# Image 1's projection ahead of its variance, and dense zero matmuls ahead of the first convolution tap, in a fused state-space and neighbourhood-attention kernel

## The chip, the cores and the metric

The kernel runs on the 8 cores of one Trainium2 chip. Each core has a tensor engine (PE, with its weight loads shown as PEld), a vector engine (DVE), a scalar engine (ACT), a GpSimd engine (POOL) and an engine that issues transfers (SP). Every engine works through its own list of instructions in order and waits on semaphores. The 16 images are split two to a core, and the cores don't talk to each other. The metric is the device time in microseconds (us) of the slowest core.

## The reference

The input x has 16 images of 96 channels and 32 x 32 positions, in float32. Two residual layers follow each other, each behind a group norm over groups of three channels.

```python
x = x + _L0_conv_ref(_gn(x), ...)      # three branches, then a layer norm and a projection
x = x + _L1_conv_ref(_gn(x), ...)      # neighbourhood attention, three windows

def branch(xi):                         # layer 0, for x and its two mirror images
    h = conv3x3(xi) + conv1_b           # 96 -> 32 channels
    xn = _ln(seq, norm1_w, norm1_b)
    return _mamba(xn, ...) + skip_scale * xn
y = concatenate([y1, y2, y3], axis=2)
y = _ln(y, norm_w, norm_b) @ proj_w.T + proj_b
```

In the first layer `_mamba` is a selective scan over the 1024 positions, with 64 inner channels and 16 states. In the second layer each of the three branches has two heads of 16 channels and windows of 3, 5 and 7 with dilations 1, 2 and 3; softmax over the window, then a projection and the residual.

## The kernel before

Each core holds its two images (0 and 1) in SBUF. The program has three stages. The start-up loads x and the weights, centres the convolution weights over the output channels (so that the mean of the layer norm falls away), normalises x by groups and runs the 3 x 3 convolution as nine matmuls per half image, all three branches at once in 96 rows. Then come the scans: 6 units (2 images x 3 branches) of 8 tiles each, 128 rows (channel and state) by 1024 positions. In each tile PE spreads two inputs over the rows, ACT takes an exponential in PSUM, DVE multiplies and scans, POOL multiplies by the output row, and PE sums over states. The last stage is the attention, 25 pairs (a block of queries, both heads) per image: PE computes scores, DVE adds a bias and takes the maximum, ACT the exponential, DVE the reciprocal, POOL the shares, PE transposes and multiplies by the values.

The order of the work on every engine is written out by hand in `schedule()`: `put` appends items to the lists of all engines (or of those named), `at` hangs items on a tile or pair of the loops, and each engine's code then walks its list and does its part of an item, or nothing. Semaphores make an item wait for another engine's part of it.

Two places matter here.

At the start (line 187) the items come in the order statistics, group mean, centring of taps, turning of taps, group variance, scale, apply. On PE this is: `gmean` (line 959, a 2-column matmul with the group averages), `center_taps` (line 939, nine 32-column matmuls, each two instructions, on the convolution weights `r_conv` that lie in `hs`, and a constant matrix), `gvar` (line 963), then the first four taps (line 979; 8 instructions, since a float32 matmul is two). DVE copies the centred taps to their three mirrored places (`turn_taps`, lines 1449 to 1452), computes the scale (line 1435) and normalises a part of the image (line 1501); ACT normalises the rest. The two loads involved are issued by different engines: the constants by ACT (line 1216), x of image 0 and then the convolution weights by SP (lines 807 and 808).

Between the scans and the attention of image 0 (lines 295 to 303), image 1's output goes through a layer norm over the 96 channels and a projection. The items are `center` (PE line 1109, then a square on ACT), `var2` (PE line 1113 averages the squares; ACT takes logarithm and exponential for the reciprocal root), `proj` (PE line 1116 multiplies the weights, folded with the centring, by `ys`; DVE multiplies the result by the reciprocal root, line 1610). `proj` on PE needs only `ys`, which `out` has written; only its part on DVE needs `var2`. ACT's square has to wait for DVE and POOL to have split the queries and keys of image 0 into three bfloat16 parts (line 788), because the buffer `sq` is in use until then. Matmuls that make image 0's values (`values`, PE line 1144, 32 columns each, in groups of four steps from `values(0, 4)`) are put between these steps as filler. They all go to one PSUM bank, and ACT copies them out by branch (`value`). The scores of image 0 (PE line 1160) wait for 12 transfers that bring the split queries and keys into place (SP line 910).

Small matmul results take turns in six PSUM banks (`fronts`); `bank_of` says which bank an item uses, and an item on PE waits until the item before it in its bank has been read. `center`, `var2` and `proj` of image 1 use banks 0 and 1 (by half image). `y_ps`, the bank of the state sums, is also `fronts[3]`, and `fronts[4]` is half of `dt_ps[1]`, which the scans use and into which the attention's transposes go later.

## Time and profile before

| what | value |
|---|---|
| median of 3 runs | 374.31 us (374.0 to 376.11) |
| the profiled execution | 374.52 us, of it the slowest core's span 372.7 us |
| spans of the 8 cores | 366.1 to 372.7 us (slowest: core 6) |
| busy on core 6: PE, DVE, ACT, POOL | 79%, 76%, 57%, 52% |
| chain that ended last: PE, DVE, issue, ACT | 46%, 27%, 17%, 5% |

The profile is one execution. A time in a row is counted from the start of that core's span, so what lies around the span (374.52 - 372.7 = 1.8 us) is in no row. A busy share is an average over the three stages; the two places above are short stretches at the start and at about three quarters of the span, and they are read from the rows of those stretches.

### The profile page before, as it was taken

Reading aid. Unit: us, or ns where it says so; the run is one execution under the profiler, and the core shown is the slowest. Engines: PE = TensorE matmul, PEld = TensorE weight load, DVE = VectorE, ACT = ScalarE, POOL = GpSimd, SP = SyncE. Lnnn points to the kernel's source line nnn. Section 1 sums busy time; section 2 is a strip of 40 time slices with the busy share of each in tenths; the row PEclk is TensorE's granted clock in tenths of the full one; section 3 lists DMA queues with packets and bytes.
Section 4 is the critical chain, followed back from the end, with each engine's and each line's share of the span. In section 5 each row is a group of like instructions: output and inputs, shape, how many; then the busy total and the mean of one; then the engine's idle time right before and its main releaser. Section 6 shows DMA issues by size and latency. Waiting matters only on the chain.

```text
span 372.7 us, 4774 instructions; the slowest of 8 cores (366.1 to 372.7 us)
## 1 busy us (share of the span) xinstructions
PE 294.8 (79%) x1494; PEld 122.6 (33%) x1494; DVE 282.9 (76%) x525; ACT 212.5 (57%) x450; POOL 195.4 (52%) x182
## 2 busy tenths in 40 slices
PE   0799999967666776675877697498889989998884
PEld 0533223312110110110121131112257757965652
DVE  3423267885799989999999999998725576787883
ACT  1121486457666584675465474184442898986681
POOL 2200003575368866984865586696421755663560
PEclk9999999997885898988788879659965599996999
DMA  7759531653044704420340062002591029800001
GB/s 190 161 49 84 114 49 44 159 139 86 0 59 91 170 5 78 120 70 14 95 105 0 15 144 55 0 1 47 73 121 14 0 38 124 100 3 20 25 3 42
DMA packets 16251, 25.22 MB, mean 68 GB/s; under 512 B 3006, under 2 KB 10384, under 8 KB 16226
## 3 DMA queue, kind: packets, MB, share of 16 engines
q1 hardware_dynamic: 16082, 24.52, 35.6%
q10 hardware_dynamic: 144, 0.39, 0.4%
q8 instruction: 12, 0.20, 0.2%
q14 instruction: 13, 0.11, 0.1%
HBM read 11.92 MB, written 3.57 MB: 42 GB/s over the span
## 4 chain that ended last, share of the span: by engine, by line
PE 46%; DVE 27%; issue 17%; ACT 5%; POOL 2%; DMA 2%; ACTq 0%; DVEq 0%
DVE hs L1586 11%; PE psum L979 9%; DVE hs L1579 6%; PE psum L1144 4%; PE psum L1178 3%; PE psum L1135 3%; PE psum L1201 3%; PE psum L1093 2%; PE psum L1076 2%; PE psum L1002 2%; DMA xin<-in_x 2%; PE psum L1160 2%; DVE stack L1630 2%; PE psum L1056 2%; PE psum L924 2%
## 5 line engine op out<-in xcount | busy, mean ns | idle before, releaser
L1735 POOL TENSOR_TENSOR hs<-hs,arena 128x1024 f32<-128x1024 f32 x47 | 111.3, 2369 | 60.4 <-DVE hs L1586 21.5
L1586 DVE TENSOR_TENSOR_SCAN hs<-psum,hs 128x1024 f32<-128x1024 f32 x48 | 109.3, 2277 | 1.9 <-ACT psum L1214 1.9
L1214 ACT ACTIVATE psum<-psum,a_col 128x1024 f32<-128x1024 f32 x48 | 51.9, 1083 | 62.6 <-PE psum L1076 58.6
L1579 DVE TENSOR_TENSOR hs<-psum,arena 128x1024 f32<-128x1024 f32 x48 | 58.1, 1211 | 13.0 <-PE psum L1056 8.8
L1762 POOL TENSOR_TENSOR stack<-stack,rden 128x384 f32<-128x384 f32 (+4 forms) x50 | 34.8, 698 | 36.9 <-DVE rden L1637 36.8
L1076 PE MATMUL psum<-stack,pick_dt 96*128 96x512 bf16 x90 | 33.3, 458 | 22.6 <-DVE hs L1586 22.6
L1214 ACT ACTIVATE stack<-stack,mx 128x192 f32<-128x192 f32 (+4 forms) x100 | 41.2, 414 | 9.2 <-DVE mx L1630 9.1
L1056 PE MATMUL psum<-stack,pick_dt 96*128 96x512 bf16 x90 | 32.9, 454 | 13.3 <-DVE hs L1579 13.2
L979 PE MATMUL psum<-early 96*96 96x512 f32 x72 | 36.2, 646 | 1.9 <-DVE early L1501 1.9
L1093 PE MATMUL psum<-hs,consts 128*32 128x512 f32 x192 | 32.4, 756 | 0.1
L1630 DVE CUSTOM_DVE_ANT_0 stack<-psum,bias 128x192 f32<-128x192 f32 (+4 forms) x100 | 27.2, 308 | 5.6 <-PE psum L1160 5.3
L1178 PE MATMUL psum<-consts,stack 128*96 128x128 f32 (+4 forms) x164 | 27.9, 287 | 1.7 <-POOL stack L1762 0.7
L742 DVE COPY xz<-psum 96x512 f32<-96x512 f32 (+1 forms) x32 | 21.7, 680 | 6.8 <-PE psum L1178 6.6
L1076 PEld LDWEIGHTS psum<-stack,pick_dt 96*128 96x128 bf16 x90 | 7.3, 108 | 56.9 <-DVE hs L1586 37.7
L797 POOL TENSOR_TENSOR hs<-hs,part 128x512 f32<-128x512 f32 x1 | 1.2, 1156 | 44.3 <-ACT part L1214 44.3
L1056 PEld LDWEIGHTS psum<-stack,pick_dt 96*128 96x128 bf16 x90 | 6.6, 103 | 50.5 <-DVE hs L1579 29.4
L1144 PEld LDWEIGHTS psum<-wts,early 96*80 96x80 f32 (+4 forms) x164 | 20.0, 208 | 3.9 <-issue 3.2
L1144 PE MATMUL psum<-wts,early 96*80 96x32 f32 (+4 forms) x164 | 20.2, 283 | 0.1
L1178 PEld LDWEIGHTS psum<-consts,stack 128*96 128x96 f32 (+4 forms) x164 | 18.8, 138 | 3.9 <-issue 1.9
L979 PEld LDWEIGHTS psum<-early 96*96 96x96 f32 x72 | 11.8, 175 | 22.4 <-issue 20.4
L1214 ACT ACTIVATION_READ_ACCUMULATOR stack<-stack,mx 128x1 f32 (+3 forms) x100 | 18.9, 189 | 0.0
L1214 ACT ACTIVATE part<-arena 128x512 bf16<-128x512 f32 x20 | 12.1, 623 | 10.9 <-DVE arena L1557 8.4
(184 smaller groups left out, 487.7 us busy)
## 6 DMA issues: line engine op xcount, KB each, us to landing
arena<-bc_scratch SPq DMA_DIRECT2D x10, 512.0 KB
stack<-part SPq DMA_DIRECT2D x24, 192.0 KB, 3.0
qk_st<-parts SPq DMA_DIRECT2D x12, 192.0 KB, 6.2
hs<-parts SPq DMA_DIRECT2D x12, 192.0 KB, 6.6
xn<-xseq SPq DMA_DIRECT2D x4, 512.0 KB, 6.7
xin<-in_x SPq DMA_DIRECT2D x2, 384.0 KB, 7.2
out<-xin SPq DMA_DIRECT2D x4, 192.0 KB, 2.1
plane_scratch<-plane_scratch SPq DMA_DIRECT2D x2, 332.8 KB
```

Of the source, the lines that this page charges most:

```text
L979: i = nc.tensor.matmul(conv_ps[I][h][0:C, :], conv_w[:, tap, :], xpad[:, I, y0 + h * H // 2:y0 + (h + 1) * H // 2, x0:x0 + W], start=tap = ...
L1056: i = nc.tensor.matmul(dx_ps[:, columns(h)], pick_dt[:, t // 2, :], stack[:, v, 1, 2 * h + t % 2, :], start=True, stop=True)
L1076: i = nc.tensor.matmul(dt_ps[T % 2][:, columns(h)], pick_dt[:, t // 2, :], stack[:, U % 2, 0, 2 * h + t % 2, :], start=True, stop=True)
L1093: i = nc.tensor.matmul(y_ps[o:o + CB, :], sum_states[:, m, :], hs[:, (U * TILES + 2 * m + g) % RING, columns(h)], start=m == 0, stop=m == ...
L1144: m = nc.tensor.matmul(front[0:nk, index * CB:(index + 1) * CB], positions(xg[:, br, :], br, i, c), v_w[:, br, :], start=True, stop=True)
L1178: m = nc.tensor.transpose(pt_ps[0:nk, bank(I, p), o:o + nq], sc[0:nq, ring(I, p), h, at:at + nk], ident[0:nq, 0:nq])
L1214: return nc.scalar.activation(out, in_, func, **k)
L1579: tt(hs[:, T % RING, :], dx_ps, bc[:, v, 0, :], ALU.mult).then_inc(u_done, 1)
L1586: nc.vector.tensor_tensor_scan(state, dt_ps[T % 2], state, 0.0, ALU.mult, ALU.add).then_inc(scan_done, 1)
L1630: nc.vector.tensor_tensor_reduce(sc[0:nq, r, h, 0:nk], s_ps[0:nq, bank(I, p), h * SEG:h * SEG + nk], bias(br, i, h), -1.0, 3e38, ALU.add, ...
L1735: tt(state, state, bc[:, v, 1, :], ALU.mult).then_inc(hc_done, 1)
L1762: tt(e, e, rden[0:nq, r, :].rearrange("p (h o) -> p h o", o=1).to_broadcast([nq, HEADS, nk]), ALU.mult).then_inc(norm_done, 1)
```

## The change

At the start, `center_taps` comes first on PE, and a new item `warm` issues matmuls of zeros: six behind the centring, two behind `gmean`, five behind `gvar`. A `warm` matmul has a 96 x 96 stationary and a 96 x 512 moving operand, both bfloat16 views of a part of `ys` that DVE sets to zero as its first instruction (a new semaphore tells PE). It writes into `y_ps` and nobody reads it. SP issues the load of the convolution weights ahead of that of x, not behind it.

Behind the scans, image 1's `proj` follows `center` directly on PE, and `var2` comes behind it; on the other engines `var2` stays ahead of `proj`. The two halves of `proj` use banks 3 and 4. The filler groups that stood between the three steps now stand behind them, and there are three of them ahead of the first scores where there were four; all further groups move back by one place in the pair loop. The transposes of pair 1 wait until `proj` has been read, since they go to the same bank.

```diff
--- before.py
+++ after.py
@@ -184,7 +184,7 @@
         return [[x for step in g for x in (step, ("value", *step[1:3]))[:1 + (step[3] == 7 + (step[2] == 2))]] for g in groups]
 
 
-    put(("stats", 0), ("gmean", 0), ("center_taps",), ("turn_taps",), ("gvar", 0), ("gscale", 0), ("apply", 0), ("a_col",), ("stats", 1))
+    put(("center_taps",), ("warm", 6), ("stats", 0), ("gmean", 0), ("warm", 2), ("turn_taps",), ("gvar", 0), ("warm", 5), ("gscale", 0), ("apply", 0), ("a_col",), ("stats", 1))
     put(conv(0, 0, 0, 4), ("conv_bias",), ("gmean", 1), conv(0, 0, 4, 6), ("gvar", 1), ("gscale", 1), ("apply", 1), conv(0, 0, 6, 9))
     put(conv(0, 1, 0, 4), ("var", 0, 0), ("xhat", 0, 0), ("join_weights",), ("flip", 0, 1, 0), conv(0, 1, 4, 9), ("flip", 0, 0, 0),
         ("var", 0, 1), ("xhat", 0, 1), ("flip", 0, 0, 1), ("flip", 0, 1, 1))
@@ -295,10 +295,11 @@
     put(("sum", last, TAPS - 2), ("sum", last, TAPS - 1),
         ("ahi", 0, 0), ("arest", 0, 1), ("arest", 0, 0), ("amid", 0, 1), ("qk_load", 0, 0, 0), ("amid", 0, 0), ("gate", last),
         ("out", 1, 0), ("out", 1, 1), ("alo", 0, 1), ("alo", 0, 0), ("zero", 1), *(("qk_load", 0, f, m) for m in (1, 2) for f in (1, 0)))
-    for name in ("center", "var2"):
-        put((name, 1, 0), (name, 1, 1), *fill.pop(0))
-    put(("proj", 1, 0), ("proj", 1, 1), ("astats", 1))
-    put(*fill.pop(0), *fill.pop(0))
+
+    put(("center", 1, 0), ("center", 1, 1))
+    put(("proj", 1, 0), ("proj", 1, 1), ("var2", 1, 0), ("var2", 1, 1), on=("pe",))
+    put(("var2", 1, 0), ("var2", 1, 1), ("proj", 1, 0), ("proj", 1, 1), on=OTHERS)
+    put(*fill.pop(0), ("astats", 1), *fill.pop(0), *fill.pop(0))
     for n, steps in enumerate(fill):
         at(pair(0, n), *steps)
 
@@ -401,6 +402,8 @@
         return STARTUP_BANK[item]
     if item == ("aout", 1, 1):
         return 1
+    if item[0:2] == ("proj", 1):
+        return 3 + item[2]
     return int(item[0] in ("out", "center", "var2", "proj") and item[1:] == (1, 1))
 
 
@@ -554,6 +557,7 @@
         w_ps = sem("w_ps")
         bias_ps = sem("bias_ps")
         conv_ready = sem("conv_ready")
+        warm_zeroed = sem("warm_zeroed")
         select_done = sem("select_done")
         turn_done = sem("turn_done")
         conv_b_done = sem("conv_b_done")
@@ -663,6 +667,7 @@
         toep1 = raw_tile(128, HEADS, SPAN1 * N1)
         toep2 = [raw_tile(11 * n, HEADS, ROW2) for n in (11, 10)]
 
+        warm = ys[:, 0:HALF // 2].bitcast(BF16)
         ctx.enter_context(nc.allow_non_contiguous_dma(reason="small weights and bias planes, once"))
         block = ctx.enter_context(nc.Block())
         xflat = io["x"].rearrange("b c h w -> c b (h w)")
@@ -804,8 +809,8 @@
 
         @block.sync
         def _(sp):
+            sp.dma_start(r_conv, io["conv1_w"].rearrange("o c h w -> o (c h w)")).then_inc(conv_loaded, 16)
             sp.dma_start(xin[:, 0:1, :], xflat[:, 0:1, :]).then_inc(x_loaded[0], 16)
-            sp.dma_start(r_conv, io["conv1_w"].rearrange("o c h w -> o (c h w)")).then_inc(conv_loaded, 16)
             sp.dma_start(wts[:, :], io["weights"]).then_inc(w_loaded, 16)
             sp.dma_start(xin[:, 1:2, :], xflat[:, 1:2, :]).then_inc(x_loaded[1], 16)
             sp.dma_start(rest[:, 0:TAPS * 128].rearrange("p (k c) -> p k c", k=TAPS), io["pick_dt"]).then_inc(rest_loaded, 16)
@@ -938,6 +943,12 @@
                     for tap in range(CONV_TAPS):
                         m = nc.tensor.matmul(dx_ps[0:C, tap * CB:(tap + 1) * CB], conv_v[:, tap, :], center, start=True, stop=True)
                     m.then_inc(w_ps, 1)
+                elif name == "warm":
+
+                    if item[1] == 6:
+                        pe.wait_ge(warm_zeroed, 1)
+                    for n in range(item[1]):
+                        nc.tensor.matmul(y_ps[0:C, :], warm[0:C, 0:C], warm[0:C, :], start=True, stop=True)
                 elif name == "conv_bias":
 
                     pe.wait_ge(w_loaded, 16)
@@ -1169,6 +1180,8 @@
                     pe.wait_ge(norm_done, q + 1)
                     if q == 0:
                         pe.wait_ge(scan_done, NTILES)
+                    elif q == 1:
+                        read_of(pe, ("proj", 1, 1))
                     if q >= 2:
                         copied(pe, *divmod(q - 2, PAIRS))
                     for h in range(HEADS):
@@ -1413,6 +1426,7 @@
         def _(dve):
             tt, stt = nc.vector.tensor_tensor, nc.vector.scalar_tensor_tensor
 
+            nc.vector.memset(ys[:, 0:HALF // 2], 0.0).then_inc(warm_zeroed, 1)
             nc.vector.memset(eps[:, :], EPS)
             nc.vector.memset(xseq[:, :, 0:TAPS - 1], 0.0)
             nc.vector.memset(xpad[:, :, :, :], 0.0).then_inc(zeroed, 1)
```

On PE, from the first instruction to the first four taps (`small` holds the group statistics, `hs` the raw convolution weights, `early` the padded image and the turned taps), before:

```order
L959 MATMUL psum<-small,consts 96x2
L939 MATMUL psum<-consts,hs 96x32 x9
L963 MATMUL psum<-small,consts 96x1
L979 MATMUL psum<-early 96x512 x4
L944 MATMUL psum<-wts,consts 96x1
```

and now (`ys` are the zeros):

```order
L944 MATMUL psum<-consts,hs 96x32 x9
L951 MATMUL psum<-ys 96x512 x6
L970 MATMUL psum<-small,consts 96x2
L951 MATMUL psum<-ys 96x512 x2
L974 MATMUL psum<-small,consts 96x1
L951 MATMUL psum<-ys 96x512 x5
L990 MATMUL psum<-early 96x512 x4
```

The nine centring matmuls move ahead of the group mean, and 6 + 2 + 5 zero matmuls stand between them and the taps.

On PE, from the end of the scans to the third and fourth scores (`ys,consts` is `center`, `sq,consts` is `var2`, `ys,proj_w` is `proj`, `wts,early` are the values of image 0, `qk_st` are scores, `small` the group statistics of image 1), before:

```order
L1109 MATMUL psum<-ys,consts 96x512 x2
L1144 MATMUL psum<-wts,early 96x32 x8
L1113 MATMUL psum<-sq,consts 96x512 x2
L1144 MATMUL psum<-wts,early 96x32 x8
L1116 MATMUL psum<-ys,proj_w 96x512 x2
L1144 MATMUL psum<-wts,early 80x32 x16
L1160 MATMUL psum<-qk_st 128x192 x2
L1160 MATMUL psum<-qk_st 128x160 x2
L1144 MATMUL psum<-wts,early 121x32 x4
L1120 MATMUL psum<-small,consts 96x2
L1160 MATMUL psum<-qk_st 121x121 x2
L1144 MATMUL psum<-wts,early 110x32 x4
```

and now:

```order
L1120 MATMUL psum<-ys,consts 96x512 x2
L1127 MATMUL psum<-ys,proj_w 96x512 x2
L1124 MATMUL psum<-sq,consts 96x512 x2
L1155 MATMUL psum<-wts,early 96x32 x16
L1155 MATMUL psum<-wts,early 80x32 x8
L1171 MATMUL psum<-qk_st 128x192 x2
L1171 MATMUL psum<-qk_st 128x160 x2
L1155 MATMUL psum<-wts,early 80x32 x8
L1131 MATMUL psum<-small,consts 96x2
L1171 MATMUL psum<-qk_st 121x121 x2
L1155 MATMUL psum<-wts,early 121x32 x4
L1135 MATMUL psum<-small,consts 96x1
```

The projection moves from behind the second filler group to directly behind `center`, `var2` loses the filler on both sides, and half of the sixteen 80-row value matmuls moves behind the first two scores, with the 121-, 110- and 100-row groups each one score later.

On ACT, from the first copy of values on (`stack,den` are the exponentials of the pairs, `xseq`, `xn` and `part` the copies of values out of PSUM, `early<-xin` the group norm of image 1), before:

```order
L1214 ACTIVATE xseq<-psum 96x16x2x16
L1214 ACTIVATE xn<-psum 80x16x2x16
L1214 ACTIVATE stack,den<-stack,mx 128x192 x2
L1214 ACTIVATE stack,den<-stack,mx 128x160 x2
L1214 ACTIVATE stack,den<-stack,mx 121x121 x2
L1214 ACTIVATE small<-psum,eps 96x1
L1214 ACTIVATE small<-small 96x1
L1214 ACTIVATE stack,den<-stack,mx 128x192 x2
L1214 ACTIVATE part<-psum 121x4x2x16
L1214 ACTIVATE part<-psum 110x4x2x16
L1214 ACTIVATE part<-psum 100x2x16
L1214 ACTIVATE early<-xin,small 96x1024
```

and now:

```order
L1227 ACTIVATE xseq<-psum 96x16x2x16
L1227 ACTIVATE stack,den<-stack,mx 128x192 x2
L1227 ACTIVATE stack,den<-stack,mx 128x160 x2
L1227 ACTIVATE xn<-psum 80x16x2x16
L1227 ACTIVATE stack,den<-stack,mx 121x121 x2
L1227 ACTIVATE small<-psum,eps 96x1
L1227 ACTIVATE small<-small 96x1
L1227 ACTIVATE stack,den<-stack,mx 128x192 x2
L1227 ACTIVATE early<-xin,small 96x1024
L1227 ACTIVATE stack,den<-stack,mx 128x160 x2
L1227 ACTIVATE part<-psum 121x4x2x16
L1227 ACTIVATE part<-psum 110x4x2x16
```

The copy of the second branch's values moves behind the exponentials of the first two pairs, and that of the third branch behind the first normalisation of image 1 and another pair.

## Rows read from the trace of the kernel before

**Rows 1.** The spans of two cores, with their mean granted clock.

```profile
core 0: 366.1 us, clock 0.886
...
core 6: 372.7 us, clock 0.872
```

**Rows 2.** Timeline of core 6, start-up; columns: start, duration, instruction, idle before.

```profile
0.74 0.42 ACTq L1216 DMA_DIRECT2D consts<-in_consts  x1
...
1.21 0.41 SPq L808 DMA_DIRECT2D hs<-in_conv_w  x1
...
8.83 0.45 PE L959 MATMUL psum<-small,consts 96*96 96x2 f32 x2 [8.83 <-DVE small L1442]
...
9.21 3.44 PE L939 MATMUL psum<-consts,hs 32*96 32x32 f32 x18
...
9.84 0.31 DVE L1432 TENSOR_TENSOR small<-small 96x1 f32<-96x1 f32 x1
...
12.58 0.48 PE L963 MATMUL psum<-small,consts 96*96 96x1 f32 x2
...
14.96 6.61 PE L979 MATMUL psum<-early 96*96 96x512 f32 x8 [1.90 <-DVE early L1501]
```

**Rows 3.** Transfers issued in the first 16 us, core 6; last column: us to landing.

```profile
consts<-in_consts ACTq DMA_DIRECT2D x1, 384.0 KB, 6.6
...
hs<-in_conv_w SPq DMA_DIRECT2D x1, 108.0 KB, 6.6
```

**Rows 4.** Timeline of PE, the first four taps on core 1 and on core 4.

```profile
13.30 5.63 PE L979 MATMUL psum<-early 96*96 96x512 f32 x8 [1.89 <-DVE early L1501]
...
13.66 6.94 PE L979 MATMUL psum<-early 96*96 96x512 f32 x8 [1.90 <-DVE early L1501]
```

**Rows 5.** Timeline of core 6, two pairs of 512-column bfloat16 matmuls in the scans.

```profile
246.22 1.03 PE L1056 MATMUL psum<-stack,pick_dt 96*128 96x512 bf16 x2 [0.47 <-DVE hs L1579]
...
254.90 0.59 PE L1056 MATMUL psum<-stack,pick_dt 96*128 96x512 bf16 x2
```

**Rows 6.** Timeline of PE on core 6, from the last centring to the first scores.

```profile
270.33 1.47 PE L1144 MATMUL psum<-wts,early 96*96 96x32 f32 x16
273.05 3.24 PE L1113 MATMUL psum<-sq,consts 96*96 96x512 f32 x4 [1.25 <-ACT sq L1214]
276.09 2.66 PE L1144 MATMUL psum<-wts,early 96*96 96x32 f32 x16
278.56 3.71 PE L1116 MATMUL psum<-ys,proj_w 96*96 96x512 f32 x4
282.06 4.39 PE L1144 MATMUL psum<-wts,early 96*80 96x32 f32 x32
286.27 0.77 PE L1160 MATMUL psum<-qk_st 96*128 96x192 bf16 x4
```

**Rows 7.** Timeline of PE on core 0, the same place.

```profile
273.78 1.93 PE L1113 MATMUL psum<-sq,consts 96*96 96x512 f32 x4 [1.25 <-ACT sq L1214]
...
278.62 2.41 PE L1144 MATMUL psum<-wts,early 96*80 96x32 f32 x32
283.03 0.77 PE L1160 MATMUL psum<-qk_st 96*128 96x192 bf16 x4 [2.00 <-DMA qk_st<-parts]
```

**Rows 8.** Windows of core 6: busy PE, PEld, DVE, ACT, POOL; granted clock; DMA share, GB/s.

```profile
15.00:20.00 5.00, 5.00 (x6) 1.74 (x7) 1.21 (x3) 0.30 (x2) 0.00 (x0) 1.00 0.71 177
...
276.00:280.00 4.00, 4.00 (x19) 3.13 (x18) 0.00 (x0) 1.91 (x3) 0.00 (x0) 0.50 1.07 120
...
290.00:300.00 10.00, 8.76 (x47) 5.93 (x49) 5.80 (x37) 9.27 (x35) 8.24 (x15) 0.63 0.00 0
```

**Rows 9.** Timeline of core 6 behind the first scores, PE and ACT.

```profile
287.14 1.83 PE L1144 MATMUL psum<-wts,early 96*121 96x32 f32 x8
...
291.41 0.43 PE L1144 MATMUL psum<-wts,early 96*100 96x32 f32 x2
...
293.34 1.24 ACT L1214 ACTIVATE early<-xin,small 96x1024 f32<-96x1024 f32 x1
```

## The prediction

> **What bounds the kernel now.** I read the spans by core first, then the chain that ended last, then the timeline of the two places the change touches, on the slowest core and on one that is ahead. Core 6 ends last with 372.7 us, core 0 takes 366.1 [rows 1], so the end belongs to one core, and what is gained counts only there. In the chain the reader is to see that the start-up is PE's almost without a break, that the scans are DVE's with help from PE, and that PE takes over again behind them. Neither place of the change hides behind another engine.
>
> In the start-up PE's first matmul is the group mean at 8.83, on the statistics; the centring follows at 9.21, the group variance can only start behind it at 12.58, and the taps at 14.96, released by DVE [rows 2]. The first eight tap instructions take 6.61 us. Four instructions of the same shape take 1.93 on core 0 later on [rows 7], and 3.24 on core 6 where the granted clock falls to 0.50 [rows 6, 8]. So the taps ran mostly at the slow level of 1.2 GHz, though the clock column reads 1.00 for 15 to 20 us [rows 8]: at the start it can't be trusted, the durations can. At the fast level eight would take about 3.7 (twice 1.93, less what pipelining overlaps).
>
> Behind the scans, core 6 goes var2 (273.05), filler, projection, filler, and the first scores follow at 286.27 without a wait [rows 6]: PE is the bound, at half clock, 13.22 us from var2 to scores. Core 0 does the same list at full clock, has 2.00 us to spare, and then waits for the queries' and keys' transfers: 283.03 - 273.78 = 9.25 us [rows 7]. That is the floor, and the transfers don't depend on PE there.
>
> **The change, part by part.** The sum is made against the profiled execution's 374.52 us, 0.21 above the median.
>
> Start-up. PE may begin when constants and convolution weights are there. The constants are issued at 0.74 and land 6.6 later, at 7.35; the weights, issued at 1.21, also land after 6.6, at 7.8 [rows 2, 3]. Ahead of x they should land earlier; I take 7.4 for the start, 7.9 at worst. The centring takes 3.4 (9.21 to 12.58) [rows 2]: 10.8. A zero matmul costs between 0.44 (the difference of a slow and a fast pair) and 0.52 (half the slow pair) at the slow level, half that at the fast one [rows 5]; I take 0.44, as the following matmul hides an end. Six are 2.6: 13.4. Only then comes the group mean, whose statistics are ready some 4 us earlier even if x lands half a microsecond later behind the weights: SP's swap is hidden. From the group mean to DVE's last step is 1.32 (8.83 to 9.84 + 0.31), so the group variance stands at 14.8, the two zeros in between hidden; from it to the taps is 2.38 as before (12.58 to 14.96) [rows 2], with five zeros beside ACT and DVE, 2.2 at most. Taps at 17.2: 2.2 later. DVE's extra zeroing lies in the time in which it waits for x.
>
> What comes back is the taps' speed: 6.61 - 3.7 = 2.9 on core 6, 1.9 on core 1, 3.2 on core 4 [rows 2, 4]. How soon does the clock rise? Slow taps take 0.86 each (6.94 / 8 with the end taken off), so core 1 with 5.63 ran about five slow and core 4 all eight [rows 4]: the rise came 4.3 to 6.9 us after the first tap. The dense zeros begin at 10.8, hence 15.1 to 17.7, about when the taps start. Net gain on core 6 0.7, core 1 -0.3, core 4 1.0; I take **0.6**. Ends: 1.1 gained (the clock rises among the first zeros and they shrink) to 2.2 lost (it doesn't rise).
>
> In the Trainium skill, "TensorE: Matmul & The Clock Gate", Part 1 on the clock gate, the slow clock is the default and the gate follows how busy the array has been. By that zeros count like taps, and the sum is the one above; that the start is slow agrees with the 6.61 us. No row here shows a matmul of zeros.
>
> Projection. With banks of its own it needs only `ys`, so it goes where the first filler went, at 270.33, and is through by 272.1, ahead of var2 at 273.05, which waits for ACT's square [rows 6] and doesn't move. On core 6 the clock fell in that stretch, behind 1.47 us of 32-column filler and a pause; now 1.8 us of 512-column matmuls stand there. If it holds, as on core 0 [rows 7], var2 ends at 274.8, two filler groups at 277.7, the half group, behind ACT's copy, at about 279.5, and the scores come at the floor: 273.05 + 9.25 = 282.3. That is **3.97** less than 286.27. DVE's multiplication, statistics and POOL's addition move up with it and are late for nobody.
>
> What is paid back. The half of the 80-row filler that goes behind the first scores (half of 4.39, so 2.2 at the slow level, since PE now pauses before the scores and is slow behind them, as on core 0) isn't removed. Before, the 100-row group at 291.41 came 5.1 us behind the first score; now that group also stands behind one more score, so about 7.5 to 8. ACT's normalisation of image 1 waits for it and started at 293.34, 7.1 behind the score [rows 9]; POOL's too. So both start about 1.1 late, and ACT, busy 9.27 of 10 us in that stretch [rows 8], has the 100-row copy behind it instead of in front. I take **1.5**, between 0 (idle time elsewhere swallows it) and 2.2 (the whole filler). The new wait of the transposes is nothing: `proj` has been read some 10 us earlier.
>
> A row against the forecast: PE was busy 4.00 of 4.00 us in 276 to 280 and stayed at 0.50 [rows 8]. The filler there, without a pause, did not bring the clock back; so it must not be lost. The Trainium skill, same page, section "Why this matters for your kernels", advises keeping idle gaps out between bursts so as not to lose the clock. By that rule alone unbroken filler would do; the row says otherwise, and the second rival below follows the row.
>
> The sum: 374.52 - 0.6 - 3.97 + 1.5 = 371.45, so **371.4 us**.
>
> **The rivals.**
>
> *The zeros don't raise the clock.* The taps come 2.2 us late and as slow as now: 374.52 + 2.2 - (3.97 - 1.5) = 374.2. For it: no row shows zeros. Against it: the engine runs them like any matmul.
>
> *The clock still falls at var2.* Then var2 ends at 276.1, two filler groups take 2 x 2.47 and half of the 80-row one 2.1 [rows 6], with ACT's copy between: scores at 283.8, a gain of 2.5 in place of 3.97: 372.9. For it: on core 6 the stretch has a pause of a microsecond in either kernel. Against it: core 0 kept the clock through such a pause.
>
> *The end passes to another core.* Cores that already stand at the floor gain nothing there and pay the 1.5. Core 0 has 83.1 us from score to end, core 6 has 86.4. A core with score at 283.0 and 86.4 behind it ends at 283.0 + 86.4 + 1.5 - 0.6 + 1.8 (around the span) = 372.1. For it: core 0's wait. Against it: core 0 ends 6.6 us ahead now.
>
> *The slow clock lasts into the pair loop: slower.* PE, which now pauses ahead of the scores, begins the pairs at half clock. The windows show 0.63 on average over 290 to 300 on core 6 [rows 8], so (7.4 us at a half and 2.6 at full) the clock came back at 297.4, 11.1 us behind the score. With PE busy nearly all the time from there, each microsecond by which the rise comes later costs up to 0.5. From 6.2 us later on the 3.07 of the sum is gone; at 10 us it is 371.4 + 5 = 376.4. For it: more filler of 32 columns stands in those pairs, which didn't bring the clock back in 276 to 280. Against it: the scores and float32 transposes that did are all still there.
>
> **How the numbers follow.** Forecast 0.48, its own range 369.4 (nothing paid back, 1.1 at the start) to 372.6; no rise from zeros 0.13; fall at var2 0.15; another core 0.12; slow clock in the pairs 0.12. A measurement of this kernel can tell about 0.5%, 1.9 us, from no change, so faster is below 372.4 and slower above 376.2. Faster: 0.42 of the forecast, and 0.06, 0.08 and 0.04 of the second, third and first rival, 0.60. Slower: most of the last rival and little of the first, 0.10. The rest, 0.30, is within. The range goes from 369.0 to 374.6, which leaves out the slow end of the last rival and the best cases.
>
> **What would show it.** In the changed profile: taps at about 17, eight of them in about 3.7 us; group mean at about 13.4; PE's projection ahead of var2, var2 at full clock, four instructions in 1.9; a wait of PE on the transfers of queries and keys ahead of the scores on nearly all cores, 9.3 us from var2 to scores; and ACT's first normalisation of image 1 some 8 us behind the first score. The prediction is wrong if the eight taps still take over 5 us, if the scores don't wait for a transfer, or if the time from the first score to the end of a core grows by more than 2.2 us.

## The result, and the profile after

The changed kernel takes 373.58 us (median of 20 runs, 370.91 to 376.08). The kernel before took 375.88 us in the 20 runs beside it, so the ratio is 0.9944, with a 95% interval of 0.9922 to 0.9965: a gain of 2.1 us, between 1.3 and 2.9. The forecast was 371.45, a gain of 3.07. The profiled execution of before, 374.52 us, was a low draw of its own kernel, by 1.4 us; the median of three runs was as low. The gain itself is 0.8 to 1.0 short of the sum. The start-up's term alone missed by 0.8; how far that accounts for the shortfall is said with the prediction below. The times given here and below are medians of all executions of a kernel, while ratios, intervals and mean cores leave out those in which one die ran at a lower clock or that stood well above the fastest, so that a median and its ratio need not match.

The spans by core of the changed kernel, with their mean granted clock, as in [rows 1]:

```profile
core 0: 368.0 us, clock 0.893
...
core 3: 371.6 us, clock 0.867
...
core 6: 366.5 us, clock 0.888
```

Core 3 ends last now. Core 6, which ended last before with 372.7, is the first to end. The page of the changed kernel gives 80% busy for PE (79% before) and a chain of 43% PE, 24% DVE, 16% issue and 7% DMA (46, 27, 17 before): a transfer has come into it.

The start-up on core 3 (timeline: start, duration, instruction, idle before), to be held against [rows 2]:

```profile
7.27 3.44 PE L944 MATMUL psum<-consts,hs 32*96 32x32 f32 x18 [7.27 <-DMA consts<-in_consts]
8.77 1.28 DVE L1453 BATCH_NORM_STATS2 bst<-xin 96x6 f32<-96x512 f32 x2 [5.19 <-DMA xin<-in_x]
...
10.64 2.80 PE L951 MATMUL psum<-ys 96*96 96x512 bf16 x6
...
13.23 0.37 PE L970 MATMUL psum<-small,consts 96*96 96x2 f32 x2
...
13.46 1.07 PE L951 MATMUL psum<-ys 96*96 96x512 bf16 x2
...
14.38 0.45 PE L974 MATMUL psum<-small,consts 96*96 96x1 f32 x2
...
14.70 2.35 PE L951 MATMUL psum<-ys 96*96 96x512 bf16 x5
...
16.84 5.33 PE L990 MATMUL psum<-early 96*96 96x512 f32 x8
...
19.40 0.28 PEld L990 LDWEIGHTS psum<-early 96*96 96x96 f32 x1 [0.57 <-issue]
20.25 0.20 PEld L990 LDWEIGHTS psum<-early 96*96 96x96 f32 x1 [0.57 <-issue]
20.72 0.16 PEld L990 LDWEIGHTS psum<-early 96*96 96x96 f32 x1 [0.27 <-issue]
21.14 0.16 PEld L990 LDWEIGHTS psum<-early 96*96 96x96 f32 x1 [0.27 <-issue]
```

The six zeros take 2.80, the five 2.35: 0.47 each, the slow level of [rows 5], to the last of them. PE has no pause from 7.27 on. The taps' weight loads are 0.85 apart up to 20.25, and 0.42 to 0.47 from there: the clock came to its full level at about 20.3, late in the taps, which began at 16.84. The clock column again can't tell: it reads 1.00 from 12 to 17 (windows below).

The place behind the scans on core 3, PE alone, against [rows 6, 7]:

```profile
274.68 1.88 PE L1127 MATMUL psum<-ys,proj_w 96*96 96x512 f32 x4
277.39 1.93 PE L1124 MATMUL psum<-sq,consts 96*96 96x512 f32 x4 [0.84 <-ACT sq L1227]
279.16 2.83 PE L1155 MATMUL psum<-wts,early 96*96 96x32 f32 x32
282.67 1.98 PE L1155 MATMUL psum<-wts,early 96*80 96x32 f32 x16 [0.68 <-ACT xseq L1227]
286.60 0.77 PE L1171 MATMUL psum<-qk_st 96*128 96x192 bf16 x4 [1.96 <-DMA qk_st<-parts]
287.17 2.25 PE L1155 MATMUL psum<-wts,early 96*80 96x32 f32 x16
```

Projection and var2 run at full clock (1.88 and 1.93), and the first scores wait 1.96 for the transfers, 9.21 behind var2. All eight cores do so, with 9.10 to 9.29; before, two did and six took 12.96 to 13.27. The half of the 80-row filler that now stands behind the first scores costs 2.25, at the slow level. ACT's first normalisation of image 1 comes 7.96 us behind the first score (7.1 before [rows 9]):

```profile
294.56 1.24 ACT L1227 ACTIVATE early<-xin,small 96x1024 f32<-96x1024 f32 x1 [0.58 <-PE psum L1155]
```

The windows of core 3 (length; busy PE, PEld, DVE, ACT, POOL; granted clock; DMA share and GB/s), against [rows 8]:

```profile
12.00:17.00 5.00, 5.00 (x16) 2.69 (x15) 3.25 (x15) 1.53 (x5) 2.03 (x9) 1.00 0.85 179
...
290.00:300.00 10.00, 9.89 (x48) 8.04 (x48) 4.78 (x31) 7.80 (x28) 6.73 (x13) 0.50 0.00 0
```

Means over the eight cores of one profile each, in us:

| stretch | before | after | difference |
|---|---|---|---|
| start to the step behind the taps (`conv_bias`) | 20.39 | 20.75 | +0.36 |
| from there to var2 (the scans) | 251.62 | 252.94 | +1.32 |
| var2 to the first score | 12.21 | 9.17 | -3.04 |
| first score to the end | 85.34 | 85.81 | +0.47 |
| span | 369.56 | 368.66 | -0.90 |

The second row needs care: the same stretch differs by 5 us between the cores of one kernel, for a reason that comes up below.

### The profile page after: what moved, and what is told of

Its sections match the earlier page's. It is cut to its first block, busy times and chain, and to the rows that moved or that the text cites. A ratio compares the mean times of both kernels' runs of the same rounds, so it can differ in the third digit from the quotient of the medians.

```text
span 371.6 us, 4802 instructions; the slowest of 8 cores (366.5 to 371.6 us)
## 1 busy us (share of the span) xinstructions
PE 297.5 (80%) x1507; PEld 120.3 (32%) x1507; DVE 282.7 (76%) x526; ACT 212.3 (57%) x450; POOL 195.4 (53%) x182
## 4 chain that ended last, share of the span: by engine, by line
PE 43%; DVE 24%; issue 16%; ACT 8%; DMA 7%; SPq 0%; ACTq 0%; DVEq 0%; POOL 0%
DVE hs L1600 9%; PE psum L990 9%; DVE hs L1593 5%; PE psum L1191 3%; PE psum L1146 3%; PE psum L1155 3%; PE psum L1214 3%; DMA qk_st<-parts 3%; PE psum L1087 2%; DMA stack<-part 2%; PE psum L1104 2%; PE psum L1013 2%; DVE stack L1644 2%; PE psum L1171 2%; ACT early L1227 2%
## 5 line engine op out<-in xcount | busy, mean ns | idle before, releaser
L1087 PE MATMUL psum<-stack,pick_dt 96*128 96x512 bf16 x90 | 34.9, 478 | 22.2 <-DVE hs L1600 22.2
L1067 PE MATMUL psum<-stack,pick_dt 96*128 96x512 bf16 x90 | 34.7, 476 | 12.6 <-DVE hs L1593 10.3
L1104 PE MATMUL psum<-hs,consts 128*32 128x512 f32 x192 | 35.2, 819 | 0.2
L990 PE MATMUL psum<-early 96*96 96x512 f32 x72 | 35.0, 626 | 0.0
L1155 PE MATMUL psum<-wts,early 96*80 96x32 f32 (+4 forms) x164 | 18.7, 271 | 0.8 <-ACT xseq L1227 0.7
L1155 PEld LDWEIGHTS psum<-wts,early 96*80 96x80 f32 (+4 forms) x164 | 18.1, 193 | 2.2 <-issue 0.9
```

The costliest lines, as they stand in the source:

```text
L990: i = nc.tensor.matmul(conv_ps[I][h][0:C, :], conv_w[:, tap, :], xpad[:, I, y0 + h * H // 2:y0 + (h + 1) * H // 2, x0:x0 + W], start=tap = ...
L1067: i = nc.tensor.matmul(dx_ps[:, columns(h)], pick_dt[:, t // 2, :], stack[:, v, 1, 2 * h + t % 2, :], start=True, stop=True)
L1087: i = nc.tensor.matmul(dt_ps[T % 2][:, columns(h)], pick_dt[:, t // 2, :], stack[:, U % 2, 0, 2 * h + t % 2, :], start=True, stop=True)
L1104: i = nc.tensor.matmul(y_ps[o:o + CB, :], sum_states[:, m, :], hs[:, (U * TILES + 2 * m + g) % RING, columns(h)], start=m == 0, stop=m == ...
L1155: m = nc.tensor.matmul(front[0:nk, index * CB:(index + 1) * CB], positions(xg[:, br, :], br, i, c), v_w[:, br, :], start=True, stop=True)
```

## The experiments

My first theory was the prediction's: the second half of the change gives its full floor, the start-up loses its small gain because the clock rises later than the zeros were to make it. The rivals were that zeros don't count at all, that x's later arrival costs, and that the payback behind the scores eats the gain. "Mean core" is below the mean span over all cores and all runs that were compared, with its standard error behind +-; it shows less chance than the slowest core does (before 369.88 +- 0.15, after 368.48 +- 0.13). The kernel before stood at 370.26 beside the first four experiments, at 369.52 beside the next four and at 370.21 beside the two combined ones, so differences below about 0.7 between these groups mean nothing.

### Each half alone

The second half alone keeps the start-up and SP's order of before. Against the changed kernel, the first line of the order (the zeros' code and the exchange of SP's loads go with it):

```diff
-put(("center_taps",), ("warm", 6), ("stats", 0), ("gmean", 0), ("warm", 2), ("turn_taps",), ("gvar", 0), ("warm", 5), ...
+put(("stats", 0), ("gmean", 0), ("center_taps",), ("turn_taps",), ("gvar", 0), ("gscale", 0), ...
```

> The kernel before with the second half of the change alone (projection ahead of the variance in banks of its own, three filler groups ahead of the scores). Theory (the gain is the second half's, the start-up gives none): var2 at full clock (four instructions in 1.9 us), var2 to first scores 9.2 us on all cores with a wait on the transfers of queries and keys, first score to end 0.5 us longer than before; about 2.5 us faster than before (ratio about 0.993), that is at least as fast as the whole change. Rival (each half brings a part): 1 to 1.5 us faster, slower than the whole change.

It takes 371.76 us, ratio 0.9887 (0.9859 to 0.9916): a gain of 4.2, twice that of the whole change and more than the 2.5 expected. The mean core is at 367.64, 2.6 below before; in the kernel's time the slowest core adds to that. On PE of core 3:

```profile
272.59 1.93 PE L1116 MATMUL psum<-sq,consts 96*96 96x512 f32 x4 [0.84 <-ACT sq L1219]
...
281.82 0.77 PE L1163 MATMUL psum<-qk_st 96*128 96x192 bf16 x4 [2.63 <-DMA qk_st<-parts]
```

The first half alone keeps the order behind the scans and the banks of before. Against the changed kernel, in part:

```diff
...
-put(("proj", 1, 0), ("proj", 1, 1), ("var2", 1, 0), ("var2", 1, 1), on=("pe",))
...
+for name in ("center", "var2"):
+    put((name, 1, 0), (name, 1, 1), *fill.pop(0))
...
```

> The kernel before with the first half alone (centring first, 13 zero matmuls, the load of the convolution weights ahead of x). Theory: the first taps start 9.6 us behind the landing of the constants, about 1.6 us later than before on the mean of the cores, and take 5.2 us in place of 6.3; the step behind the taps comes 0 to 1 us later, and the whole is 0 to 0.7 us slower than before (ratio 1.000 to 1.002). Rival (the start-up also upsets the scans, which took 1.3 us longer on the mean of the cores in the profile of the changed kernel): 1.5 to 2 us slower, and the time from the taps' end to var2 again 252.9 and not 251.6.

375.91 us, ratio 0.9995 (0.9969 to 1.0022): nothing in the kernel's time. The mean core, though, is at 371.40 +- 0.27 beside 370.26 +- 0.28, so 1.1 slower. Eight taps take 5.34 on the mean of the cores (6.26 before), but they start at 15.09 (14.19), and the step behind them stands at 20.36, where it stood at 20.39: in this profile the start-up shows none of the 1.1. Behind the scans no core was at the floor here; var2 to score took 12.65 to 13.29 on all eight, as on core 3:

```profile
271.06 3.23 PE L1121 MATMUL psum<-sq,consts 96*96 96x512 f32 x4 [1.25 <-ACT sq L1222]
...
284.25 0.77 PE L1168 MATMUL psum<-qk_st 96*128 96x192 bf16 x4
```

So the whole gain is that of the second half, and the first half takes some of it back.

### Which zeros do something

Without any zeros, the centring first and SP's loads exchanged as in the change:

```diff
-("center_taps",), ("warm", 6), ("stats", 0), ("gmean", 0), ("warm", 2), ("turn_taps",), ("gvar", 0), ("warm", 5), ...
+("center_taps",), ("stats", 0), ("gmean", 0), ("turn_taps",), ("gvar", 0), ...
```

> The whole change without the 13 zero matmuls. Theory (only an unbroken run of full-width matmuls counts for the clock, zeros or not, and the first eight zeros only delay the group mean): the taps start about 2 us earlier than in the whole change, held by the later landing of x now, and are slow as before the change, 5.6 to 6.9 us for eight; the rise comes 4.3 to 6.9 us behind the first tap. The step behind the taps about 1 us earlier than in the whole change. Rival (zeros don't count at all, the taps of the whole change are faster for another reason): eight taps take 5.2 us here too.

371.63 us, ratio 0.9876 (0.9843 to 0.9909), better than the whole change. Taps start at 12.67 on the mean core and take 6.18, as slow as before; on core 0:

```profile
12.99 5.71 PE L990 MATMUL psum<-early 96*96 96x512 f32 x8 [1.60 <-DVE early L1515]
```

Only the five behind the group variance, in the time in which PE waits for DVE there (1.60 above):

```diff
-("center_taps",), ("warm", 6), ("stats", 0), ("gmean", 0), ("warm", 2), ("turn_taps",), ("gvar", 0), ("warm", 5), ...
+("center_taps",), ("stats", 0), ("gmean", 0), ("turn_taps",), ("gvar", 0), ("warm", 5), ...
```

> The whole change with only the five zero matmuls behind the group variance. Theory (unbroken run): taps start as early as without zeros, about 2 us earlier than in the whole change, and take 5.2 us on the mean, as the five zeros ahead of them count; the rise comes 3.6 to 6.8 us behind the first of the five zeros; the step behind the taps 1.5 to 2.5 us earlier than in the whole change, and the whole kernel as much faster. Rival (all 13 zeros were needed for what the taps gained): the eight taps take 6.3 us, and only the earlier start remains, 1 us.

371.07 us, ratio 0.986 (0.9829 to 0.989). On core 0:

```profile
11.21 2.35 PE L951 MATMUL psum<-ys 96*96 96x512 bf16 x5
13.35 5.12 PE L990 MATMUL psum<-early 96*96 96x512 f32 x8
```

On the mean core the taps start 2.45 behind the group variance and take 5.16; without zeros it was 2.07 and 6.18. So the five cost 0.4 and give 1.0, of which the mean core shows 0.2 at most (366.37 +- 0.17 against 366.57 +- 0.05 without zeros). With all thirteen the eight taps took 5.20: the first eight zeros gave nothing, and the six of them ahead of the group mean make it start 5.97 behind the centring's start, in place of 3.60.

The opposite, the eight without the five (the whole change, but for this):

```diff
-("turn_taps",), ("gvar", 0), ("warm", 5), ("gscale", 0), ...
+("turn_taps",), ("gvar", 0), ("gscale", 0), ...
```

> The whole change without the five zeros behind the group variance: six ahead of the group mean and two ahead of the variance stay. If only a run that is unbroken up to the taps counts, these eight give nothing: eight taps take 6.2 us, as with no zeros, and start at 15.4. If the zeros add up over the small matmuls between them, the taps take 5.2 to 5.5 us.

Eight taps take 6.32 on the mean core, as with none at all; they start at 14.83. Its one run, 375.18 us, tells nothing of the time. On core 0:

```profile
9.13 2.79 PE L951 MATMUL psum<-ys 96*96 96x512 bf16 x6
...
14.91 5.64 PE L990 MATMUL psum<-early 96*96 96x512 f32 x8 [1.58 <-DVE early L1515]
```

PE also waits 1.58 us ahead of the taps here, so this kernel alone can't tell the small matmuls from the pause. The broken run below can: nothing pauses in it.

### Zeros or another number

The buffer filled with 1.7 in place of zero, nothing else:

```diff
-nc.vector.memset(ys[:, 0:HALF // 2], 0.0)
+nc.vector.memset(ys[:, 0:HALF // 2], 1.7)
```

> The whole change, but the 13 extra matmuls are on a constant that isn't zero (1.7 written into the buffer). Theory (their values don't matter, only that the run of full-width matmuls is unbroken): the 13 run slowly to the last, the taps start 9.6 us behind the constants and eight of them take 5.2 us on the mean, as with zeros. Rival (zeros count less than data): the clock rises up to 3 us earlier, and eight taps take 4.4 us or less.

373.54 us, ratio 0.9928 (0.9894 to 0.9962), like the whole change. Eight taps take 4.87 on the mean core (4.39 to 5.76 by core; 5.20 and 4.37 to 5.94 with zeros). Zeros and this constant do the same; data that vary were not put there.

### One run, and the same run broken

Twelve zeros in one run behind the group variance, none ahead of it:

```diff
-("center_taps",), ("warm", 6), ("stats", 0), ("gmean", 0), ("warm", 2), ("turn_taps",), ("gvar", 0), ("warm", 5), ...
+("center_taps",), ("stats", 0), ("gmean", 0), ("turn_taps",), ("gvar", 0), ("warm", 12), ...
```

> The whole change with no zero matmuls ahead of the group variance and twelve behind it. Theory (unbroken run): the rise comes 4 to 6.9 us behind the first of the twelve, which is late in the twelve or in the first taps; eight taps take about 4.0 us on the mean; the taps start about 2.5 us later than with five zeros, so the step behind them comes at about 19.1, 1.2 us later than with five. Rival (the number of zeros matters, not the unbroken run): as in the whole change with its 13, taps of 5.2 us.

Eight taps take 3.81 on the mean core, the 3.7 that the prediction had for the full clock, but they start at 15.99, and the step behind them stands at 19.73, where the five zeros have it at 17.91: 373.03 us, ratio 0.9943 (0.9911 to 0.9975). On core 0:

```profile
10.29 5.01 PE L951 MATMUL psum<-ys 96*96 96x512 bf16 x12
15.14 3.60 PE L990 MATMUL psum<-early 96*96 96x512 f32 x8
```

Then the same twelve with one small float32 matmul (two columns, on constants) between the seventh and the eighth:

```diff
 for n in range(item[1]):
+    if n == 7:
+        nc.tensor.matmul(y_ps[0:C, 0:2], mean_grp, consts[0:C, 0:2], start=True, stop=True)
     nc.tensor.matmul(y_ps[0:C, :], warm[0:C, 0:C], warm[0:C, :], start=True, stop=True)
```

> The twelve zeros behind the group variance, with one more small float32 matmul (two columns) between the seventh and the eighth; PE doesn't pause. If a small matmul in between starts the count anew, the rise is counted from the eighth zero, some 3.1 us later than the first: it comes 3.6 to 6.9 us behind that, on average 2.5 to 3 us later than with the unbroken twelve, and eight taps take 5.2 us (6.2 at most) in place of 3.81. If it is PE's busy time that counts, whatever it runs, the small matmul changes nothing: 3.8 to 4.0 us, and the first eight zeros of the whole change gave nothing for another reason (the centring and the group mean ahead of them).

Eight taps take 5.02 on the mean core (4.37 to 5.77; unbroken 3.60 to 4.39); its one run took 374.49 us. On core 0:

```profile
10.14 3.20 PE L953 MATMUL psum<-ys 96*96 96x512 bf16 x7
13.14 0.37 PE L952 MATMUL psum<-consts 96*96 96x2 f32 x2
13.37 2.35 PE L953 MATMUL psum<-ys 96*96 96x512 bf16 x5
15.51 5.77 PE L992 MATMUL psum<-early 96*96 96x512 f32 x8
```

PE doesn't pause between 10.14 and 21.2, and the taps start at the same place as with the unbroken twelve (16.11 and 15.99 on the mean core). The small matmul takes 0.2 us of the stream and 1.2 us of the taps: behind it the five zeros do what five do alone (5.16). The group mean and the group variance stand in the same way between the zeros of the change, whose taps also take what five zeros alone give.

### What the filler behind the scores costs

The whole change, with the fourth filler group ahead of the scores, as before:

```diff
-put(*fill.pop(0), ("astats", 1), *fill.pop(0), *fill.pop(0))
+put(*fill.pop(0), ("astats", 1), *fill.pop(0), *fill.pop(0), *fill.pop(0))
```

> The whole change with four filler groups ahead of the first scores, as before the change. Theory (what is paid back behind the scores comes from the half group that was moved behind them): the scores start as in the whole change, 9.2 us behind var2 and on the transfers; from the first score to the end 85.3 us on the mean of the cores and not 86.2; 0.9 us faster than the whole change, ratio to before about 0.992. Rival (it comes from PE's pause and the slow clock behind it): 86.2 as in the whole change, the same time.

372.45 us, ratio 0.9878 (0.9822 to 0.9934), where 0.992 was expected; mean core 365.21, 3.3 below the whole change. On core 3, PE and then ACT:

```profile
271.24 1.93 PE L1124 MATMUL psum<-sq,consts 96*96 96x512 f32 x4 [0.84 <-ACT sq L1227]
...
276.52 2.85 PE L1155 MATMUL psum<-wts,early 96*80 96x32 f32 x32 [0.68 <-ACT xseq L1227]
280.68 0.77 PE L1171 MATMUL psum<-qk_st 96*128 96x192 bf16 x4 [1.31 <-DMA qk_st<-parts]
```

```profile
287.36 1.24 ACT L1227 ACTIVATE early<-xin,small 96x1024 f32<-96x1024 f32 x1
```

The score still comes 9.44 behind var2 (9.34 on the mean core): the whole of the 80-row group fits into the wait. ACT's normalisation comes 6.68 behind the score in place of 7.96, and the mean core takes 83.93 from score to end in place of 85.81.

### Keeping PE busy up to the scores

Twelve matmuls of 512 columns that nobody reads, between the fillers and the first scores, so that PE doesn't pause there:

```diff
 put(*fill.pop(0), ("astats", 1), *fill.pop(0), *fill.pop(0))
+put(("hold", 12), on=("pe",))
```

> The whole change with twelve extra 512-column bfloat16 matmuls, on constants and unread, on PE between the last filler group ahead of the scores and the first scores, where PE waits for the transfers. Theory (PE begins the pairs slowly because it pauses there; the pairs' first 10 us are slow for it): the granted clock stays at 1.00 into the pairs on most cores, first score to end 2 us or more shorter than 86.2 on the mean; 2 us faster than the whole change. Rival (the pairs' start is held by ACT and POOL, or the clock falls in the pairs all the same): less than 0.7 us.

376.87 us, ratio 1.0057 (1.0021 to 1.0094): slower. Core 0, timeline of PE and its weight loads, and a window:

```profile
280.04 1.10 PEld L958 LDWEIGHTS psum<-consts 96*96 96x96 bf16 x6
280.07 4.46 PE L958 MATMUL psum<-consts 96*96 96x512 bf16 x12
281.36 0.20 PEld L958 LDWEIGHTS psum<-consts 96*96 96x96 bf16 x1 [0.22 <-issue]
281.79 0.20 PEld L958 LDWEIGHTS psum<-consts 96*96 96x96 bf16 x1 [0.22 <-issue]
...
284.35 0.49 PE L1178 MATMUL psum<-qk_st 96*128 96x192 bf16 x4
...
287.59 1.69 PE L1162 MATMUL psum<-wts,early 96*121 96x32 f32 x8 [1.29 <-ACT xn L1234]
```

```profile
288.00:294.00 6.00, 6.00 (x35) 5.45 (x34) 2.51 (x18) 4.20 (x16) 3.41 (x6) 0.50 0.01 3
```

The clock fell within the twelve themselves: the first six weight loads take 1.10 together, and from there they stand 0.43 apart. So it is on six of the eight cores; on the other two all twelve are 0.43 apart. They brought the score to 11.1 behind var2 on the mean core. The scores then ran fast (four in 0.49, where the changed kernel has 0.77), but PE waited 1.29 for ACT, and from 288 to 294 it was slow again while 6.00 of 6.00 us busy (0.50). Score to end is 87.34. The Trainium skill, "TensorE: Matmul & The Clock Gate", section "Why this matters for your kernels", advises against idle gaps between bursts. Here the gap ahead of the scores was taken away and the clock was not kept: the score came 2.0 later and the rest took 1.5 longer than with the pause. The 1.5 lies in later stretches: three cores without one in the pairs took 84.4 to 84.7 from score to end, the five with two of them (on core 0 from 315.1 to 318.5 and from 339.0 to 345.8, at 0.50) 88.9 to 89.2.

### Both readings together

The five zeros alone and four filler groups ahead of the scores:

```diff
-("center_taps",), ("warm", 6), ("stats", 0), ("gmean", 0), ("warm", 2), ("turn_taps",), ("gvar", 0), ("warm", 5), ...
+("center_taps",), ("stats", 0), ("gmean", 0), ("turn_taps",), ("gvar", 0), ("warm", 5), ...
-put(*fill.pop(0), ("astats", 1), *fill.pop(0), *fill.pop(0))
+put(*fill.pop(0), ("astats", 1), *fill.pop(0), *fill.pop(0), *fill.pop(0))
```

> The five zeros behind the group variance alone, and all four filler groups ahead of the first scores. The two readings are separate places of the program: the start-up lost by the first eight zeros (the mean core 2.1 us below the whole change) and the half filler behind the scores (another 2 to 3 us). If they are independent the gains add: taps at about 12.8 and some 5.2 us for eight, first score some 9.3 us behind var2, 84 us from the score to the end, the mean core's span near 364 and the ratio to before 0.980 (0.977 to 0.984). If the scan stage between them, whose length differs by 8 us between cores, takes up what the start-up gives, the ratio is that of the four fillers alone, 0.988, and the stretch from the taps to var2 is longer than 253.5 us. If the four fillers give nothing by themselves (that ratio had an interval of 0.982 to 0.993), it is 0.986.

369.46 us, ratio 0.9816 (0.9762 to 0.9869), mean core 363.58 +- 0.24: the lowest of all, ahead of both kernels, 4.9 below the whole change on the mean core. Taps at 12.90 in 5.22, score 9.19 behind var2, score to end 83.58, as the expectation had it for gains that add.

And the start-up of before with the new order behind the scans and four groups:

```diff
-put(*fill.pop(0), ("astats", 1), *fill.pop(0), *fill.pop(0))
+put(*fill.pop(0), ("astats", 1), *fill.pop(0), *fill.pop(0), *fill.pop(0))
```

(this on top of the second half alone)

> The start-up as before the change (no zeros, x first), the projection ahead of its variance, and all four filler groups ahead of the first scores. If the half filler behind the scores costs its slow price, this is 2 to 2.5 us faster than the second half of the change alone (ratio 0.9887): 0.983, with 9.3 us from var2 to the score on all cores and 84 us from the score to the end (86.2 with the half filler behind). If moving it only fills a wait that something else then takes, the ratio stays at 0.988 to 0.989 and the rest at 86. Against the kernel with five zeros on the same chip the difference is the start-up alone: some 1.3 us of the mean core.

373.24 us, ratio 0.9884 (0.9824 to 0.9945): by the ratio the fourth group gave nothing here (0.983 was expected), while the mean core is 2.8 below that of the second half alone (364.88 +- 0.31), and 1.3 above the kernel with five zeros. That one has the step behind the taps 2.1 earlier in its profile (18.06 against 20.20) and longer scans. The ratio goes by the slowest core. In the profiled execution that is core 2, with 90.07 us from score to end; the other seven have 83.12 to 83.44. Windows of core 2, then of core 1:

```profile
300.00:307.00 7.00, 7.00 (x17) 3.02 (x17) 3.05 (x12) 3.83 (x12) 1.54 (x2) 0.50 0.50 76
...
300.00:307.00 7.00, 7.00 (x42) 3.40 (x41) 5.18 (x19) 5.59 (x19) 1.58 (x4) 1.00 0.74 104
```

On core 2 the clock stayed at its low level from 279.9 to 307.2, 25 us behind the score (on core 1 to 294.5), though PE was busy 7.00 of 7.00 us at the end of that. The list of instructions is the same on both cores. This is the prediction's last rival, the slow clock that lasts into the pair loop, on one core in eight of a kernel, and it costs 6.8 us there, a later stretch of 3.4 us included. In the other four of its compared runs the slowest core stands 1.7 to 6.6 us above the next; no profile shows why.

## Why the prediction came out short

**The floor behind the scans: held.** The projection went ahead of var2 without moving it, var2 kept its full clock on every core of every kernel with this order, and the scores came 9.0 to 9.6 behind it (but for the kernel with unread matmuls ahead of them), as 273.05 + 9.25 had it. The prediction applied 3.97 to core 6; the mean core gained 3.04, since two cores stood at the floor already [rows 7].

**What is paid back: the size held, but its base had something else in it.** The prediction set 1.5 on top of core 6's 86.4 from score to end. Those 86.4 hold a later stretch at the low clock, from 338.4 to 345.2. In 104 core profiles of thirteen kernels (all but the one with twelve unread matmuls ahead of the scores) the time from score to end falls into steps, by the low stretches in the pairs; a short one is some 3.4 us, a long one twice that:

| fillers | none | one short | one long |
|---|---|---|---|
| order of before | 83.1 to 83.7 (5 cores) | 84.6 to 85.3 (3) | 86.4 to 86.7 (8) |
| half group behind the scores | 84.7 to 85.0 (16) | 86.2 to 86.6 (39 of 40) | 87.6 to 88.0 (8) |
| four groups, new order | 83.0 to 83.5 (19) | 84.6 to 84.8 (3) | |

Stretches that begin in a core's last 2 us aren't counted. Two cores with four groups are left over: 87.5 with a short and a long one, and the 90.07 above. Here are core 0 of the changed kernel, which has a short one from 334.7 to 338.1, core 6 of it, which has none with the same instructions at the same place, and core 6 of before:

```profile
332.00:334.00 2.00, 0.81 (x6) 0.56 (x6) 1.94 (x12) 1.48 (x6) 0.62 (x2) 1.00 0.00 0
334.00:338.00 4.00, 3.42 (x27) 2.45 (x28) 2.98 (x17) 3.56 (x15) 2.13 (x3) 0.58 0.00 0
...
332.00:334.00 2.00, 0.81 (x6) 0.56 (x6) 1.94 (x12) 1.50 (x6) 0.59 (x2) 1.00 0.00 0
334.00:336.00 2.00, 1.45 (x24) 1.26 (x26) 1.68 (x12) 1.95 (x8) 0.83 (x1) 1.00 0.00 0
336.00:338.00 2.00, 2.00 (x18) 1.20 (x14) 1.88 (x8) 1.63 (x9) 1.31 (x2) 1.00 0.00 0
...
338.00:346.00 8.00, 8.00 (x46) 4.84 (x43) 4.75 (x24) 4.93 (x22) 3.35 (x5) 0.57 0.09 26
```

PE is busy for only 0.81 of 2.00 us in 332 to 334 on both cores of the changed kernel; one loses the clock behind it, the other doesn't. In one column the half group costs 1.2 to 1.4 against the order of before and 1.6 against four groups, about the prediction's term, and a fourth group ahead of the scores takes all of it back. Between two profiles of a core the stretches can outweigh that: from score to end core 0 grew by 3.2 (83.06 to 86.28), beyond the 2.2 that the prediction names as a sign of being wrong. The half filler needn't have been behind the scores: the wait for the transfers had room for it, which the prediction didn't ask.

**The start-up: this is the step that failed.** The prediction's first sign of being wrong came: the eight taps take 5.20 us on the mean core of the changed kernel, and not 3.7. It wrote "the dense zeros begin at 10.8, hence 15.1 to 17.7, about when the taps start", and made a gain of 0.6 of it. It counted the time to the rise from the first zero and took PE's busy time as one stretch. The group mean and the group variance stand in that stretch, two matmuls of one or two columns, and the zeros ahead of them bring nothing here: five behind give 5.16 where thirteen give 5.20, one small matmul put into a run of twelve turns 3.81 into 5.02, and eight ahead alone (with a pause) give 6.32 where none give 6.18. What in the small matmul does it, its width, its type or its weight load, wasn't taken apart. Over the kernels with this start-up (40 core profiles) the taps begin 1.24 later than with that of before (24 core profiles) and run 1.05 faster, and the step behind them stands at 20.35 +- 0.15 against 20.18 +- 0.18. The term of -0.6 (taps 2.2 later, 1.9 to 3.2 back) measured +0.2. Two of its parts missed in the other direction: the centring started at 5.70, not at 7.4, since the constants, for which it waits, landed sooner on most cores than on core 6 of before, and so the taps weren't 2.2 late. x came 1.4 later behind the weights (its statistics at 7.69 against 6.28), not 0.5; that stayed hidden: even without zeros the group mean waits only 0.2 us for the statistics (core 0). The Trainium skill, "TensorE: Matmul & The Clock Gate", Part 1, has the slow level as the default that activity releases. The 3.81 agrees for an unbroken run; yet PE was busy 5.00 of 5.00 us in 12 to 17 here and its zeros stayed slow, as in [rows 8].

**The scans between: a difference that stays open.** The sum has no term for the scans. The first scan starts 39.50 us behind the step after the taps on every core of all fourteen kernels, so what the start-up gains or loses is passed on in full. From that step to var2 a core takes 248.9 to 257.0, and that goes with the time that its clock was low in it (51 to 85 us; correlation 0.72 over 112 core profiles; 23 with 61 us take 250.8 on the mean, six with 82 us take 255.8). Core 3 of the changed kernel is one of the six, and so it ends last; core 7 has the same list:

```profile
22.09:277.39 255.30, 201.87 (x677) 51.60 (x677) 211.69 (x186) 140.41 (x185) 146.70 (x102) 0.84 0.36 69
...
20.78:271.50 250.72, 194.61 (x677) 50.57 (x677) 211.52 (x186) 140.43 (x185) 146.75 (x102) 0.88 0.34 70
```

The five kernels with the whole changed start-up take 252.64 +- 0.27 there, the three with the one of before 251.66 +- 0.25, and the six that centre first with fewer zeros, with none, or with them placed otherwise, 252.78 +- 0.23. That may be why the first half costs 1.1 us of the mean core by itself and about 1 on top of the second half, where the step behind the taps shows 0.2. Whether the start-up sets how often the clock falls later, or these cores drew so, the runs don't settle.

**How far this accounts for the time.** On the mean core the parts add up: -3.04 at the floor, +0.47 behind the scores, +0.17 at the start and +0.98 in the scans, whose cause isn't shown, make -1.42, and -1.40 was measured (369.88 to 368.48). In the kernel's time the second half alone gave 4.2 where the sum has 3.97 - 1.5 = 2.47, and the first half took some 2.1 of it back where the step behind the taps shows 0.2. That the time missed the sum by about what the start-up's term missed is therefore luck in part.

**The rivals.** That zeros don't raise the clock fell: they do, in one run. That the clock still falls at var2 didn't happen on any core with the new order. The end did pass to another core, to core 3, but through a start 1.3 later than the mean and scans 2.4 longer (var2 at 277.39, the mean at 273.69), not because it had no gain at the floor. The slow clock in the pair loop wasn't seen at its size in the changed kernel: the low stretch behind the score lasted 11.8 to 13.6 us there, 9.8 to 11.7 before, 1.6 more on the mean; a long one came on one core of another kernel.

## What to carry to other kernels

Matmuls put in to bring the tensor engine's clock up are best tried in one run that reaches the work itself, and in time in which the engine waits anyway: here the five in DVE's shadow cost 0.4 us and gave 1.0 at the taps, and the eight ahead of small matmuls that others wait for delayed these by 2.4 us and gave nothing. Where a transfer is the floor, fill its wait to the end before putting work behind it (1.5 us here), and compare cores at the same number of clock falls before reading a tail's length as a cost. A gain in the mean core shows in the kernel's time only as far as the slowest core shares it.

## What was not expected of the hardware

- One two-column float32 matmul in a stream of 512-column ones, with no pause of PE, made the eight tap instructions behind it slower by 1.2 us (3.81 to 5.02 on the mean of eight cores).
- The clock fell on some cores and not on others at the same place of the same list; each 3.4 us at the low level in the pairs cost a core 1.4 to 1.7 us. In a dense run of twelve matmuls the clock fell on six cores after the first few.
- Moving a load of 108 KB ahead of one of 384 KB on SP's list brought the later one in 1.4 us later, and the earlier one landed 4.1 us after its issue on core 3, where it had taken 6.7 (6.6 on core 6 [rows 3]).
- The clock column reads 1.00 at the start of every profile here where the durations (0.47 for a zero, 0.85 for a tap) are those of the low level.
